# A graph-attention layer with its feed-forward on one core: operands transposed by DMA instead of TensorE, and the steps reordered

**Profiler page.** One profiled execution on the slowest core, in us unless ns is written; L12 is line 12 of the kernel. 1 busy time (PEld: TensorE's weight loads), 2 busy tenths in 40 slices (PEclk: granted clock), 3 DMA queues, 4 the chain that ended last, 5 costly groups with the idle time before them and its releaser, 6 DMA issues.

```text
span 524.1 us, 10321 instructions
## 1 busy us (share of the span) xinstructions
PE 486.6 (93%) x3379; PEld 303.1 (58%) x3379; DVE 460.1 (88%) x1149; ACT 333.0 (64%) x855; POOL 306.3 (58%) x428
## 2 busy tenths in 40 slices
PE   6559999999999999999999999999999999998664
PEld 4345556565666656565656666566666566565341
DVE  3338779999999999999999999999999999997865
ACT  3314584868767575848587675758485877758440
POOL 0120646666757566666667675666666776755444
PEclk9969999999999999999999999999999999999985
DMA  8400202132232223141322312231414123101034
GB/s 269 128 1 1 67 15 82 32 123 49 65 100 70 82 56 116 30 140 30 124 46 67 103 60 80 70 100 30 140 30 140 30 71 99 61 3 31 0 91 150
DMA packets 53053, 39.09 MB, mean 75 GB/s; under 512 B 26521, under 2 KB 53026, under 8 KB 53026
## 3 DMA queue, kind: packets, MB, share of 16 engines
q1 hardware_dynamic: 53008, 38.75, 25.7%
q10 hardware_dynamic: 18, 0.00, 0.0%
HBM read 19.88 MB, written 12.58 MB: 62 GB/s over the span
## 4 chain that ended last, share of the span: by engine, by line
DVE 33%; ACT 25%; PE 13%; POOL 10%; issue 7%; DMA 1%; POOLq 0%; DVEq 0%; ACTq 0%; SPq 0%
ACT ex L762 10%; PE ps L482 9%; DVE x L1043 6%; ACT w_in L809 5%; DVE st L1048 5%; ACT y_hi L757 5%; DVE w_in L1037 5%; PE ps L488 4%; DVE q_lo L1054 4%; DVE f L1145 3%; POOL rs L1337 3%; ACT fexp L796 3%; POOL fn L1392 3%; DVE mx_prior L1104 2%; ACT f_hl L818 2%
## 5 line engine op out<-in xcount | busy, mean ns | idle before, releaser
L482 PE MATMUL ps<-yw_hi,xt_hi 128*128 128x384 f16 (+1 forms) x384 | 125.2, 326 | 0.0
L482 PE MATMUL ps<-yw_hi,xt_lo 128*128 128x384 f16 (+1 forms) x384 | 124.9, 325 | 0.0
L482 PE MATMUL ps<-yw_lo,xt_hi 128*128 128x384 f16 (+1 forms) x384 | 124.9, 325 | 0.0
L757 ACT ACTIVATE y_hi<-ps 128x384 f16<-128x384 f32 (+1 forms) x128 | 56.9, 481 | 76.6 <-PE ps L482 76.5
L762 ACT ACTIVATE ex<-masked,ebias,k_att 128x128 f32<-128x128 f32 x192 | 92.1, 487 | 2.4 <-DVE ebias L1094 2.4
L1334 POOL TENSOR_SCALAR ve<-mv 128x4 f32<-128x4 f32 (+1 forms) x33 | 14.1, 428 | 105.4 <-DVE mv L1172 70.1
L1369 POOL TENSOR_TENSOR w_in<-x,brow 128x384 f32<-128x384 f32 x64 | 73.1, 1175 | 0.0
L1031 DVE TENSOR_TENSOR y_lo<-ps,y_hi 128x384 f16<-128x384 f32 (+1 forms) x128 | 68.5, 547 | 1.7 <-ACT y_hi L757 1.5
L1400 POOL TENSOR_TENSOR xb<-x_t,b 128x384 f32<-128x384 f32 x64 | 62.7, 1009 | 0.0
L1355 POOL TENSOR_SCALAR xn<-x_t,rs,nm 128x384 f32<-128x384 f32 x64 | 49.0, 776 | 9.9 <-issue 7.2
L482 PE MATMUL ps<-xt_lo,a_hi 128*128 128x512 f16 x144 | 54.6, 379 | 0.0
(11 more groups left out here) (135 smaller groups left out, 1164.1 us busy)
## 6 DMA issues: line engine op xcount, KB each, us to landing
x_t<-x SPq DMA_DIRECT2D x16, 768.0 KB, 4.7
out<-w_in SPq DMA_DIRECT2D x15, 768.0 KB, 3.6
adj_t<-adj SPq DMA_DIRECT2D x16, 256.0 KB, 4.9
w_in<-L_gnn_W SPq DMA_DIRECT2D x6, 192.0 KB, 3.8
w_in<-L_gnn_W SPq DMA_DIRECT2D x2, 576.0 KB, 8.8
out<-w_in SPq DMA_DIRECT2D x4, 192.0 KB, 2.9
brow<-L_gnn_b SPq DMA_DIRECT2D x2, 192.0 KB, 7.8
xqt<-xq SPq DMA_TRANSPOSE x17, 3.7
```

Source lines behind the costliest of these rows:

```text
L482: mm = pe.matmul(acc, st, mv, start=(opens and n == 0), stop=(closes and n == len(pairs) - 1))
L757: nc.scalar.activation(y_hi[:, half, i, lo:hi], ring_w[n % 4][:, 0:hi - lo], ACT.Copy).then_inc(y_hi_done[n], 1)
```

**Old kernel.**

| what | before |
|---|---|
| time, median of 3 runs (lowest to highest) | 527.12 us (527.11 to 531.26) |
| profiled execution: its time, its span | 526.8 us, 524.1 us |
| PE busy | 486.6 us (93%) |
| DVE busy | 460.1 us (88%) |
| ACT busy | 333.0 us (64%) |
| POOL busy | 306.3 us (58%) |
| granted clock of TensorE, mean | 0.974 |
| one DMA transpose of 128x1536 bf16, issue to landing | 3.7 us |

**Task.**

```python
# x: 64 graphs x 128 nodes x 384, f32; adj: 64 x 128 x 128, 0 or 1; D = 384
xn = layernorm(x)
q, k = xn @ W1.T + b1, xn @ W2.T + b2
att = q @ k.T / 28
dia    = softmax(where(adj == 0, -1e9, att))
prior  = softmax(where(adj == 0, -1e9, 2 * adj + 4 * adj))
F      = softmax(where(adj == 0, -1e9, dia * prior))
P      = softmax(where(adj == 1, -1e9, att))
g1 = (F @ xn) @ W3.T + b3
g2 = (P @ g1) @ W4.T + b4
x1 = x + g1 + g2
xq = int8(clip(round(layernorm(x1) / 0.02), -128, 127))
out = x1 + (xq @ weight_t) * 0.0002 + bias        # int8 weights
```

**Patch.** The normalised rows are split into f16 halves in SBUF (high by ACT, low by POOL) and each half is transposed by one DMA; P is split in the same way (ACT, DVE) and P and F take one DMA transpose each. PE's transposes, and the reads of their banks, go. Statistics of the rows are taken two groups ahead, x has four row slots, and b34 is added to x in place. On PE the z units stand after the second q unit, and the scores are issued ahead of the o units. On ACT, DVE and POOL the order within a step is new throughout. The tail's own version of the last step goes: all 16 steps are alike. The quantised rows now lie in the space of y32.

```diff
         ring_w = [ps[:, 4 + i, :] for i in range(4)]
-        q_bank = [ps[:, i, :] for i in (2, 1, 3)]
-
-        pt_bank = [ps[:, i, :] for i in (3, 0)]
-        ft_bank = [ps[:, i, :].bitcast(F16) for i in (0, 2)]
-        gt_bank = [ps[:, i, :] for i in (2, 1)]
-        xt_bank = [ps[:, i, :] for i in (0, 1, 2)]
+        q_bank = [ps[:, i, :] for i in (0, 1, 2)]
+
+        gt_bank = ps[:, 0, :]
         s_bank = ps[:, 3, :]
         mx = s_bank[:, 0:2 * G].rearrange("p (k g) -> p k g", k=2)
         attmax = s_bank[:, 2 * G:4 * G].rearrange("p (k g) -> p k g", k=2)
...
...
         mr1 = sb("mr1", [P, G])
         nm1 = sb("nm1", [P, G])
         xn = sb("xn", [P, G, D])
-        xb = sb("xb", [P, 2, G, D])
+        xh = sb("xh", [P, C, G, P], F16)
+        xl = sb("xl", [P, C, G, P], F16)
         xt_hi = sb("xt_hi", [P, 2, C, G * P], F16)
         xt_lo = sb("xt_lo", [P, 2, C, G * P], F16)
         q_hi = sb("q_hi", [P, C, G * P], F16)
...
-        xqt = sb("xqt", [P, G, C, P], BF16)
+        flat_y = y32[:].rearrange("p c d -> p (c d)").bitcast(BF16)
+        xq = flat_y[:, 0:G * D].rearrange("p (g d) -> p g d", g=G)
+        xqt = flat_y[:, G * D:2 * G * D].rearrange("p (g c m) -> p g c m", g=G, c=C)
 
...
+            load_x(first, 0, 2)
             sp.dma_start(wq_in[:], Wq.rearrange("(c p) m -> p c m", p=P)).then_inc(wq_loaded, 16)
+
+            def normalised_t(t, half, made, src, dst, into):
+
+                sp.wait_ge(ident_ready, 1)
+                sp.wait_ge(made, t + 2)
+                sp.wait_ge(s_ps, t + 0)
+                sp.dma_start_transpose(dst[:, 1 - half].rearrange("p c (g m) -> p (c g) m", g=G),
+                                       src[:].rearrange("p c g m -> p (c g m)")).then_inc(into, 16)
 
             def quantised_t(t, count, graphs):
...
 
-            def step(t, half, b, c):
+            def p_t(t):
+
+                sp.wait_ge(ident_ready, 1)
+                sp.wait_ge(p_lo_done, t + 0)
+                sp.wait_ge(gt_ps, t - 1)
+                sp.dma_start_transpose(pt_hl[:].rearrange("p h g m -> p (h g) m"),
+                                       p_hl[:].rearrange("p h g m -> p (h g m)")).then_inc(pt_in, 16)
+
+            def f_t(t):
+
+                sp.wait_ge(ident_ready, 1)
+                sp.wait_ge(f_lo_done, t + 0)
+                sp.wait_ge(o_ps[G - 1], t - 1)
+                sp.dma_start_transpose(ft_hl[:].rearrange("p h g m -> p (h g) m"),
+                                       f_hl[:].rearrange("p h g m -> p (h g m)")).then_inc(ft_in, 16)
+
+            def step(t, quarter, b, c):
+                half = quarter % 2
                 if c:
                     quantised_t(t, t - 1, (0, G))
+                if b:
+                    p_t(t)
+                if within(t, 1):
+                    normalised_t(t, half, xh_done, xh, xt_hi, xt_hi_in)
+                if b:
+                    f_t(t)
+                if within(t, 1):
+                    normalised_t(t, half, xl_done, xl, xt_lo, xt_lo_in)
+                if c:
                     g = t.value - 2
                     for i in range(G):
                         sp.wait_ge(out_done[i], t - 1)
                     dst = out_dram[g] if isinstance(g, int) else \
                         out_dram[bass.ds(g, 1)].rearrange("k n g d -> (k n) g d")
                     sp.dma_start(dst, o_t[:, half]).then_inc(stored[half], 16)
-                if not (t.peeled and t.value + 2 >= NG):
-
-
-                    sp.wait_ge(xb_done, t + 1)
+                if within(t, 2):
+
                     sp.wait_ge(keep_done, t + 1)
                     sp.wait_ge(masked_done, t + 1)
-                    load(t, half, 2)
-
-            def store_group(g):
+                    load_adj(t, half, 2)
+                if within(t, 3):
+                    if b:
+                        for i in range(G):
+                            sp.wait_ge(x1_done[i], t + 0)
+                    load_x(t, quarter, 3)
+
+            def finish():
+                t1, t2 = last(sp)
...
-
-                pe.wait_ge(xn_done, t + 2)
-                pe.wait_ge(ft_done, t + 0)
-                transpose_x(0)
-                pe.wait_ge(q_lo_done[1], t + 1)
-                transpose_x(1)
-                if b:
-                    pe.wait_ge(gt_lo_done, t + 0)
-                else:
-                    pe.wait_ge(q_lo_done[0], t + 1)
-                transpose_x(2)
-
-
-
-            def p_t(t, late=0):
...
-                pe.wait_ge(pt_lo_done, t + 0)
+                pe.wait_ge(pt_in, landed(t, 0))
                 for i in range(G):
                     rows = slice(P * i, P * (i + 1))
-                    mm = product(gt_bank[late][:, rows], [
-                        (f_hl[:, 0, i, :], pt_hi[:, rows]), (f_hl[:, 0, i, :], pt_lo[:, rows]),
-                        (f_hl[:, 1, i, :], pt_hi[:, rows])])
+                    mm = product(gt_bank[:, rows], [
+                        (f_hl[:, 0, i, :], pt_hl[:, 0, i, :]), (f_hl[:, 0, i, :], pt_hl[:, 1, i, :]),
+                        (f_hl[:, 1, i, :], pt_hl[:, 0, i, :])])
                 mm.then_inc(gt_ps, 1)
 
             def scores(t, half):
...
...
-            def step(t, half, b, c):
+            def step(t, quarter, b, c):
+                half = quarter % 2
                 ys_and_q0(t, half, b, c)
+                q_unit(half, 1)
                 if c:
                     if t.peeled and t.value == 2:
                         pe.wait_ge(wq_ready, 1)
                     z_units(t, range(G))
-                if b:
-                    pe.wait_ge(scores_read, t + 0)
-                    p_t(t)
-                    f_t(t)
-                q_unit(half, 1)
+                q_unit(half, 2)
                 if b:
                     pe.wait_ge(q_lo_done[0], t + 1)
                     pf_t(t)
-                pe.wait_ge(pt_lo_done, t + 0)
-                q_unit(half, 2)
-                transposes_x(t, b)
+                    pe.wait_ge(scores_read, t + 0)
...
 
-            def xt_high(t, half):
-
-                act.wait_ge(s_ps, t + 0)
-                for k in range(C):
-                    act.wait_ge(xt_ps[k], t + 2)
-                    nc.scalar.activation(xt_hi[:, 1 - half, k, :], xt_bank[k], ACT.Copy
-                                         ).then_inc(xt_hi_done[k], 1)
+            def x_high(t):
+
+                act.wait_ge(xn_done, t + 2)
+                act.wait_ge(xt_hi_in, landed(t, 1))
+                nc.scalar.activation(xh[:].rearrange("p c g m -> p g c m"),
+                                     xn[:].rearrange("p g (c m) -> p g c m", c=C), ACT.Copy
+                                     ).then_inc(xh_done, 1)
...
+                act.wait_ge(ft_in, landed(t, -1))
                 nc.scalar.activation(f_hl[:, 0], fn[:], ACT.Copy, scale=PS).then_inc(f_hi_done, 1)
 
-            def p_t_high(t, late=0):
-                act.wait_ge(pt_ps, t + 0)
-                nc.scalar.activation(pt_hi[:], pt_bank[late], ACT.Copy, scale=PS).then_inc(pt_hi_done, 1)
-
-            def f_t_sb(t, late=0):
-                act.wait_ge(ft_ps, t + 0)
+            def p_high(t):
+                act.wait_ge(pn_done, t + 0)
+                act.wait_ge(pt_in, landed(t, -1))
+                nc.scalar.activation(p_hl[:, 0], pn[:], ACT.Copy, scale=PS).then_inc(p_hi_done, 1)
+
+            def pf_t_high(t):
+                act.wait_ge(gt_ps, t + 0)
                 act.wait_ge(o_ps[G - 1], t - 1)
-                nc.scalar.activation(ft_hl[:].rearrange("p h g m -> p (h g m)"),
-                                     ft_bank[late], ACT.Copy).then_inc(ft_done, 1)
-
-            def pf_t_high(t, late=0):
-                act.wait_ge(gt_ps, t + 0)
-                nc.scalar.activation(gt_hi[:], gt_bank[late], ACT.Copy, scale=1.0 / PS
+                nc.scalar.activation(gt_hi[:], gt_bank, ACT.Copy, scale=1.0 / PS
...
-            def to_q0(t, half, b, c):
-
+            def step(t, quarter, b, c):
+                half = quarter % 2
+                if b:
+                    exps_att(t, DIA)
                 act.wait_ge(o_ps[G - 1], t - 1)
                 y_high(t, half, 0)
+                y_high(t, half, 1)
+                if b:
+                    exps_att(t, NOSELF)
+                y_high(t, half, 2)
+                y_high(t, half, 3)
                 if c:
 
                     act.wait_ge(nm2_done, t - 1)
                     act.wait_ge(xq_done, t - 2)
                     norm50(half, range(G))
-                y_high(t, half, 1)
-                y_high(t, half, 2)
-                if b:
-                    exps_att(t, DIA)
-                y_high(t, half, 3)
+                if b:
+                    exp_fused(t)
+                bounds(t, half)
+                if b:
+                    p_high(t)
                 y_high(t, half, 4)
-                if b:
-                    exps_att(t, NOSELF)
                 y_high(t, half, 5)
-                if b:
```

(263 more changed lines are left out.)

199 lines of the change are left out of this document (69 added, 130 removed).

**After the run.** Slower: a run takes 14.6% more time than it did.

The changed kernel took 604.65 us (median of 4 runs, 603.12 to 609.40), the kernel before 527.15 us: a ratio of 1.146, interval 1.138 to 1.155. The profiled execution took 609.4 us with a span of 607.6.

What follows compares the result with a forecast made beforehand. PE bound the old loop (28.95 of 29.00 us); after the change a ring of waits would make a step about 29.6 us, 0.9 more. Over 15 steps some 13 us, plus about 3 for start and tail: 543 us, range 508 to 562.

Steps and rivals of the forecast that it cites:

- That PE and DVE lose work: Each step: 24 transposes leave PE, about 2.8 us net, and 1.9 us of low halves leave DVE; neither engine always fed.
- PE's new load: PE's work in a step after losing the transposes, put near 25.9 us.
- 26.0 us of work a step: DVE's work in a step after losing 1.9 us of low halves, put near 26.0 us.
- The ring up to y6 and y7: From the scores' row maxima through ACT (13.0 us), DVE (about 2.6) and F's high half; DVE back at about 18.0 us.
- the second normalisation: ACT's pass in a step after both exponential sets and four y halves, put at 2.1 us.
- The step of 29.6 us: Whole step from row maxima to row maxima, put at about 29.6 us, 0.9 more than before.
- DVE's part from y6 to the last q half: Two y halves (1.0 us), prior (1.7), F's low half and three q halves with one final unit (3.2), reaching 23.9.
- the prior: DVE's operation in a step behind the last two y halves, put at 1.7 us.
- The scores: PE's matmuls in a step, starting at 23.9 us, put at 2.0 us, with 3.7 us from there to the row maxima.
- Start and end: Outside the steady loop: first operands by DMA and a tail without interleaving add about 3 us.

**Why the prediction had the direction right and the size wrong.**

The prediction was 543 us (508 to 562), 16 more than before: 0.9 us in each of 15 steps, and 3 us for start and end. The kernel took 604.7 us, 77.5 more.

**The main cause.** The changed kernel's step is a ring from one row maxima of the scores to the next, in which each engine waits for another, and ACT's order puts F's chain (fusion on DVE, normalisation on POOL, high half on ACT) inside it: the high halves of the normalised rows and of F are written before y6 and y7 are read, the last two of the eight projections y, whose banks PE needs again for the int8 product. With only this order exchanged, and every DMA transpose and all of POOL's work left in, the kernel took 546.7 us instead of 604.7: 58.0 of the 77.5 us that the change cost. The loop was then as fast as before (28.6 us a step against 28.7). Of the 4.2 us that the mean step lost, 2.8 lay ahead of the scores: the wait for F's chain, 2.2 us of DVE's time in the step followed, and about 0.5 by which three of DVE's operations were less stretched by POOL. The other 1.4 came with them, since the scores and what follows them then ran at full clock. These 58.0 us aren't the price of the order whatever else stands: with ACT's order left alone and POOL's two passes cut to one column the kernel took 555.9 us.

**That PE and DVE lose work.** The prediction said that 2.8 us of transposes leave PE and 1.9 us of low halves leave DVE in each step, and that neither would bring a gain because neither engine would be fed. That neither was fed is right: both were busy for less than 80% of the span. The DMA transposes landed in 3.2 to 3.8 us and were not what the loop waited for, since the exchange on ACT alone restored it. PE's new load was mis-added (28.95 less 2.8 is 26.2, not 25.9), on which nothing hangs. That DVE would have 26.0 us of work a step is wrong: it was busy for 385.8 us in 14 steps, 27.6 each, and for 382.5, 27.3 each, in the kernel before.

**The ring up to y6 and y7.** The prediction had this ring, with F's high half in it. It was worked out from durations of the kernel before: fusion at 15.6 us behind the row maxima, DVE back at 18.0. The trace has 15.7 and 17.9, though the second normalisation was put at 2.1 us where the table of the kernel before has 2.5. The step of 29.6 us failed behind that point: 23.9 us up to the scores and 5.7 from there. The mean step measured 25.5 and 7.0, 32.5 together; the step that was followed in the trace is one of the longest, with 34.0. Two terms were too small, and a third thing ties them together.

- DVE's part from y6 to the last q half was put at 5.9 us, and took 7.7 in the step followed. Operations with two operands in SBUF were taken at their old length or less (the prior at 1.7 us, where the kernel before took 2.0; it now took 2.9), but POOL's passes, one new and one moved, run beside them: the low half of F took 1.48 us against 0.69, a comparison of four columns 0.99 against 0.43 before and 0.16 with POOL's passes left out. Without these passes the lengths of three operations fell by 2.0 us a step in all, and the kernel took 555.9 us. The Trainium skill, "SBUF — State Buffer", section "Who interferes with whom", states that a VectorE instruction with two SBUF inputs contends with a GpSimd instruction that reads SBUF, while one with a single SBUF input, outside the modes with two ports, doesn't. This case agrees: the reduction with one operand took 686 ns with and without POOL's passes. But one operand is no safeguard by itself, whichever mode these operations ran in, which no run shows: at the start of the changed kernel the two passes that make "keep" from the adjacency (128x512, one operand in SBUF) took 1.02 and 1.22 us beside POOL's addition of b34, and 0.42 each without it.
- The scores were put at 2.0 us, their time at full clock (2.2 from the first start to the last end). In the step followed PE had been idle for over half of the 4 us ahead of them (busy for 1.68), the granted clock had fallen from 1.00 to 0.50, which is 1.2 GHz, and they took 4.0; the first o unit, and with it the row maxima, came later too (4.2 us from scores to row maxima instead of 3.7). Twelve of the 14 steps had scores longer than 2.2 us. Giving PE 14 matmuls more a step, whose results nobody reads, kept the clock up and made the kernel 11.2 us faster. The Trainium skill, "TensorE: Matmul & The Clock Gate", Part 1, says that the clock depends on how busy the engine has been; the trace agrees, with the clock at 0.50 behind that idle time and at 1.00 in the loop with 14 matmuls more.
- These two feed each other: with the scores 2 to 3 us sooner behind the row maxima, by ACT's order or by a light POOL, they ran at full clock, and that gave 1.4 us a step more each time. So the edits don't add up. Without POOL's passes the loop lost 48.8 us, with ACT's order 59.0, with both 67.4.

**Start and end.** Together they were put at 3 us. They measured 18.4 at the start and 11.4 at the end (the last interval 6.3, the rest 5.1). At the start PE waited 9.9 us for the low half of A, the matrix of the q units, which the new order on DVE put behind the prior, then made the first q units at half clock. With A's low half made earlier the first row maxima came 7.0 us sooner, but the kernel's time didn't change (604.9), so how much of the 18.4 is worth having back is open. The traces show another part, which no run tested: ACT's first y half came at 48.7 us instead of 43.2, behind POOL's second reduction over the partitions, which ended at 44.1 instead of 38.7; the low half of the first rows (3.5 us, to 37.9) now stands ahead of it on POOL. The end was read from the trace only: the old kernel had an interleaved order for its last steps and the new one hasn't, but putting it back wasn't tried.

**What was left of the gain.** Even in the right order there was none: 546.7 us against 526.7. The loop isn't where these 20.0 us lie. By the profiled executions, whose spans are 21.4 us apart, its 14 intervals took 396.3 us against 401.6, 5.3 less, most of it in the first; the start was 16.9 us longer and the end, with the last interval, 9.8. In the steady loop a step took 28.6 us, as before, with DVE busy for 336.6 of 350 us and PE for 326.2. The 1.9 us a step that were taken from DVE were spent again: 1.3 us on the three operations beside POOL's passes, 0.6 on the clip (1126 to 1401 ns) and the quantising (1286 to 1580 ns), which stayed long without POOL's two passes; why is open. DVE wasn't the only limit either: with POOL's passes cut as well the step fell by 0.5 us only, to 28.1. Whether the DMA transposes with the old order of all engines would gain anything was not tried.

**What to carry to other kernels.**

When work is taken off a full engine, follow the ring from one iteration to the next through every engine's program order, and keep out of it what nobody in the ring needs: an item placed ahead of the reads that free another engine's banks costs its whole wait. Price a DVE operation with two SBUF operands beside POOL at its stretched length. If PE falls idle just ahead of a critical product, look at its length: here it was above that at full clock in 12 of 14 steps. A test with useless matmuls shows whether this is in the path, if they are few enough to end before PE's operands are there: 14 a step made the kernel faster (593.4 us), 27 did not (614.0). And price the first and the last step by themselves: here they cost 29.8 of the 83.5 us between the two spans, where 3 had been forecast.

**What the runs showed of the hardware that wasn't expected.**

A VectorE comparison of 128x4 elements took 0.99 us beside POOL's passes and 0.16 without them. Its length was about that of one POOL instruction (the subtraction of 128x384 has a mean of 1016 ns), as if it had waited for one to end; that reading is not tested. In the kernel before it took 0.43 us. And PE with more work made a kernel faster: 593.4 us against 604.7.
